# Several stages of a four-layer kernel joined across their borders, the diagonal cut of the attention moved from TensorE to GpSimd, and layer 3's first norm in tiles

### What is the reference?

```python
xn = layernorm(x)
# layer 0: v,k,g,q projections, g = sigmoid; a cumulative sum of k*v over the tokens
x = x + q * cumsum(k * v) * g + down(silu(gate(xn)) * up(xn))   # weights by a table of 16 values
# layer 1: 8 causal heads of 16, rotary; FFN of 1408 with int weights
x = x + attention1(xn) @ OUT_w.T + OUT_b + qffn(xn)
# layer 2: the kernel adds the one-token attention branch as xn @ (Wv Wo), and
# 64 experts (4 for each token, capacity 128) with a shared FFN
x = x + attention2(xn) + experts(xn) + shared(xn)
# layer 3: 16 causal heads of 32, rotary, and 16 heads with one shared key and value
x = x + attention3(xn) @ Wo.T + bo + attention4(xn)
```

### What was edited?

- Layer 1's first norm is computed inside layer 0's FFN; its buffers lie in those of layer 0's `xn`, and layer 1's first weights are fetched there too. The down products use six PSUM banks.
- The attention's mask products are gone from the score steps. GpSimd sets the cut elements of the exponentials to zero, two heads at a time, and the weighing waits for it.
- The clearing of attention 1's buffers is split: the part for the first block first, the rest beside the fetches, with GpSimd's as 4-byte elements.
- The output products of both attention stages are issued in the attention's own block. In layer 1's they stand together with layer 2's first norm and the product of its `wv` and `wo`, whose weights are fetched in the attention. Layer 2's shared weights come in four pieces.
- Layer 3's first norm is done for 128 tokens at a time as the experts' rows are fetched and summed, and its weight loads wait for the rows of two tiles.
- The buffer of zeros that clears `slots_x` is half as wide.

```diff
@@ -629,7 +645,8 @@
...
-    back = sb("x_back0", [P, 2, C, TB])
+    back = [xn[:, n, :].rearrange("p (c n) -> p c n", c=C) for n in range(2)]
+    next_norm.borrow(xn[:, 2:4, :])
@@ -657,10 +684,13 @@
...
             sp.wait_ge(saved.sem, 16 * NB)
+            grp.wait_filled(sp, 0, LAST - 1)
             for b in range(NB):
                 if b >= 2:
                     grp.wait_emptied(sp, 0, LAST + C * (b - 1) - 1)
-                sp.dma_start(back[:, b % 2, :, :], stash[:, :, b * TB:(b + 1) * TB]).then_inc(back_in[b % 2].sem, 16)
+                sp.dma_start(back[b % 2], stash[:, :, b * TB:(b + 1) * TB]).then_inc(back_in[b % 2].sem, 16)
+                if b == 1:
+                    load(sp, k, [(next_w[:, :, :, :], k.io["L1_w"])], first=True)
 
@@ -675,13 +705,16 @@
...
                 for oc in range(C):
-                    g = LAST + C * b + oc
-                    grp.wait_free(pe, 0, g)
+                    if (b, oc) == (1, 2):
+                        next_norm.tensor_mean(pe, 0)
+                    if (b, oc) == (2, 1):
+                        next_norm.tensor_var(pe, 0)
+                    wait_down_free(pe, C * b + oc)
...
-                        m = pe.matmul(k.ps[:, grp.bank(g), :], look.w_down[0:rows, j, oc * P:(oc + 1) * P],
+                        m = pe.matmul(k.ps[:, down_bank(C * b + oc), :], look.w_down[0:rows, j, oc * P:(oc + 1) * P],
                                       hidden(j, b)[0:rows, :], start=j == 0, stop=j == J0 - 1)
...
+            next_norm.scalar(act, 0)
...
+            grp.wait_emptied(pool, 0, LAST + C - 1)
+            next_norm.pool_x(pool, 0)
+            next_norm.pool_squares(pool, 0)
...
+                if b == 0:
+                    next_norm.vector_centre(dve, 0)
+                if b == 2:
+                    next_norm.vector_scale(dve, 0)
@@ -889,7 +930,8 @@
...
+        evacuated, cut = tally("evacuated"), tally("cut")
+        diagonal_steps = [s for s, (u, qb, j) in enumerate(steps) if j >= TPB * qb]
@@ -989,6 +1033,8 @@
...
+                if not whole:
+                    sp.wait_ge(ready_more.sem, NMORE)
                 fetch_keys_halves(0, slice(TB, T))
@@ -1014,6 +1061,8 @@
...
+                            pe.wait_ge(ready_more.sem, NMORE)
                         pe.wait_ge(qst_in[b % 2].sem, 64 * (b // 2 + 1))
@@ -1028,23 +1077,10 @@
...
-                def masks(s):
-
-                    u, qb, j = steps[s]
-                    if j < TPB * qb:
-                        return
-                    if s > 0:
-                        pe.wait_ge(exp_done.sem, 2 * s)
-                    at = span(s).start
-                    for g in range(G):
-                        pe.matmul(k.ps[:, g, at:at + P], k.ident_b[:, :], k.maskT_b[:, :],
-                                  start=True, stop=False, skip_group_check=True)
-
                 def score(s):
 
@@ -1057,7 +1093,7 @@
...
                         m = pe.matmul(k.ps[:, g, cols], kf[at:at + K_S, keys, j * P:(j + 1) * P],
-                                      qf[at:at + K_S, slot, cols], start=not diagonal, stop=not whole,
+                                      qf[at:at + K_S, slot, cols], start=True, stop=not whole,
                                       skip_group_check=True)
@@ -1071,6 +1107,8 @@
...
                     pe.wait_ge(exp_done.sem, 2 * s + 2)
+                    if s in diagonal_steps:
+                        pe.wait_ge(cut.sem, 2 * diagonal_steps.index(s) + 2)
@@ -1084,7 +1122,6 @@
...
-                masks(0)
                 for s in range(NS):
@@ -1094,9 +1131,9 @@
...
-                    if s + 1 < NS:
-                        masks(s + 1)
                 weigh(NS - 1)
+                pe.wait_ge(max_emptied.sem, NI)
+                finish.tensor(pe, evacuated, NBLOCKS)
 
@@ -1120,13 +1157,28 @@
...
+                finish.scalar(act)
 
             @block.gpsimd
             def _(pool):
                 if not whole:
-                    pool.memset(qst[64:128, :, :, :], 0.0).then_inc(ready.sem, 1)
-                    pool.memset(kst[64:128, :, :, :], 0.0).then_inc(ready.sem, 1)
-                finish.gpsimd(pool, o_raw, evacuated, NBLOCKS)
+                    pool.memset(kst[64:128, 0, :, 0:TB].bitcast(F32), 0.0).then_inc(ready.sem, 1)
+                    pool.memset(qst[64:128, :, :, :].bitcast(F32), 0.0).then_inc(ready.sem, 1)
+                    pool.memset(kst[64:128, 0, :, TB:T].bitcast(F32), 0.0).then_inc(ready_more.sem, 1)
+                    pool.memset(kst[64:128, 1, :, :].bitcast(F32), 0.0).then_inc(ready_more.sem, 1)
+                for s in range(NS):
+                    for pair in range(2 if s in diagonal_steps else 0):
+                        e = expT[:, s % 2, 2 * pair:2 * pair + 2, span(s).start:span(s).start + P]
+                        pool.wait_ge(exp_done.sem, 2 * s + pair + 1)
+                        pool.affine_select(out=e, in_=e, compare_op=ALU.is_ge, fill=0.0, base=0,
+                                           pattern=[[0, 2], [1, P]], channel_multiplier=-1).then_inc(cut.sem, 1)
+                    for g in range(G):
+                        if s - 1 - g in last_step:
+                            finish.gpsimd(pool, last_step.index(s - 1 - g), g, o_raw, evacuated)
+                for g in range(G):
+                    finish.gpsimd(pool, NBLOCKS - 1, g, o_raw, evacuated)
+                finish.close(pool, NBLOCKS)
+                finish.pool(pool)
 
@@ -1160,11 +1212,15 @@
...
 
+                LATER = 3 if whole else 3 + G - 1
                 if whole:
                     dve.memset(ones_b[:, :], 1.0).then_inc(ready.sem, 1)
                 else:
-                    dve.memset(kf[:, :, :], 1.0).then_inc(ready.sem, 1)
-                    dve.memset(qf[:, :, :], 0.0).then_inc(ready.sem, 1)
+                    dve.memset(kf[:, 0, 0:TB], 1.0).then_inc(ready.sem, 1)
+                    dve.memset(qf[:, 0, :], 0.0).then_inc(ready.sem, 1)
+                    dve.memset(kf[:, 0, TB:T], 1.0).then_inc(ready_more.sem, 1)
+                    dve.memset(qf[:, 1:SLOTS_B, :], 0.0).then_inc(ready_more.sem, 1)
+                    dve.memset(kf[:, 1, :], 1.0).then_inc(ready_more.sem, 1)
                 dve.wait_ge(ready.sem, NREADY)
                 for n in range(ahead):
@@ -1173,10 +1229,40 @@
...
+                            finish.vector(dve, last_step.index(s - LATER - part), part, o_raw, evacuated)
+                finish.first_adds(dve)
                 for part in range(finish.PARTS):
                     finish.vector(dve, NBLOCKS - 1, part, o_raw, evacuated)
+                finish.last_adds(dve)
...
+class Out:
...
+    def group(self, pe, b, oc):
+
+        n = C * b + oc
+        if n >= len(self.RING):
+            pe.wait_ge(self.joined.sem, n - len(self.RING) + 1)
+        project(pe, self.core.ps[:, self.RING[n % len(self.RING)], :],
+                lambda c: self.weights[:, c, oc * P:(oc + 1) * P],
+                lambda c: self.heads_out[:, c, b * TB:(b + 1) * TB], self.weights.shape[1])\
+            .then_inc(self.projected.sem, 1)
+
+    def add(self, dve, b):
+        for oc in range(C):
+            n = C * b + oc
+            xs = self.core.x[:, oc, b * TB:(b + 1) * TB]
+            dve.wait_ge(self.projected.sem, n + 1)
+            dve.scalar_tensor_tensor(xs, self.core.ps[:, self.RING[n % len(self.RING)], :], self.bias[:, oc:oc + 1], xs,
+                                     ALU.add, ALU.add).then_inc(self.joined.sem, 1)
...
 class MoveHeads:
...
+    def tensor(self, pe, evacuated, blocks):
+        pe.wait_ge(self.core.loaded.sem, self.core.loaded.base)
+        for b in range(NB):
+            if b == 2:
+                self.norm.tensor_mean(pe, 0)
+                pe.wait_ge(evacuated.sem, blocks)
+                self.combine(pe, 0)
+            if b == 3:
+                self.norm.tensor_var(pe, 0)
+            pe.wait_ge(self.divided.sem, b + 1)
+            for oc in range(C):
+                self.out.group(pe, b, oc)
+        self.combine(pe, 2)
+
+    def combine(self, pe, first):
+        for ic in range(first, first + 2):
+            if ic >= 2:
+                pe.wait_ge(self.copied.sem, ic - 1)
+            project(pe, self.core.ps[:, 4 + ic % 2, :], lambda c: self.wv[:, c, ic * P:(ic + 1) * P],
+                    lambda c: self.wo[:, c, :]).then_inc(self.combined.sem, 1)
+
+    def scalar(self, act):
+        self.norm.scalar_square(act, 0)
+        for ic in range(C):
+            act.wait_ge(self.combined.sem, ic + 1)
+            act.activation(self.wvo[:, ic, :], self.core.ps[:, 4 + ic % 2, :], ACT.Copy).then_inc(self.copied.sem, 1)
+            if ic == 1:
+                self.norm.scalar_root(act, 0)
+
+    def pool(self, pool):
+        pool.wait_ge(self.out.joined.sem, C)
+        self.norm.pool_x(pool, 0)
+        self.norm.pool_squares(pool, 0)
+
+    def first_adds(self, dve):
+        self.out.add(dve, 0)
+        self.out.add(dve, 1)
```

(209 more changed lines are left out.)

211 lines of the change are left out of this document (99 added, 112 removed).

### Where does the old version spend its time?

One profiled execution on the slowest core, in us unless ns is written; L12 is line 12 of the kernel. 1 busy time (PEld: TensorE's weight loads), 2 busy tenths in 40 slices (PEclk: granted clock), 3 DMA queues, 4 the chain that ended last, 5 costly groups with the idle time before them and its releaser, 6 DMA issues. The chain is left out here.

```text
span 4240.3 us, 50066 instructions
## 1 busy us (share of the span) xinstructions
PE 3885.4 (92%) x19748; PEld 1630.5 (38%) x19748; DVE 2055.6 (48%) x3982; ACT 1317.7 (31%) x1887; POOL 324.5 (8%) x338
## 2 busy tenths in 40 slices
PE   7999999699996987999988499988899999999998
PEld 3444444344442223444466244432233333333333
DVE  6665530322114763333122366646666666677661
ACT  4456630111111552111022122213344444444442
POOL 1100000100002011222100322100000000000000
PEclk8999999899997998999999699989999999999999
DMA  6010000200001202100299433231021010000001
GB/s 254 9 52 20 19 34 13 106 15 5 10 15 35 35 12 84 38 22 16 99 343 346 158 113 107 90 98 46 24 54 46 24 39 17 24 23 18 24 2 40
DMA packets 132078, 268.19 MB, mean 63 GB/s; under 512 B 19716, under 2 KB 63108, under 8 KB 129632
## 3 DMA queue, kind: packets, MB, share of 16 engines
q1 hardware_dynamic: 108192, 216.16, 15.8%
q0 software_dynamic: 12288, 28.21, 2.2%
q10 hardware_dynamic: 11392, 20.98, 1.3%
HBM read 181.57 MB, written 89.06 MB: 64 GB/s over the span
## 5 line engine op out<-in xcount | busy, mean ns | idle before, releaser
L1140 DVE TENSOR_REDUCE part_max<-ps 128x1 f32<-128x512 f32 (+2 forms) x1600 | 898.1, 603 | 467.1 <-PE ps L1027 460.1
L1118 ACT ACTIVATE expT<-ps 128x1024 f32<-128x1024 f32 (+3 forms) x800 | 673.0, 893 | 930.0 <-PE ps L1065 802.4
L1027 PE MATMUL ps<-kst,qst 128*128 128x512 bf16 (+4 forms) x1600 | 476.7, 360 | 51.9 <-DVE part_max L1140 39.2
L1059 PE MATMUL ps<-qf,kf 32*128 32x512 f32 (+3 forms) x3200 | 411.2, 584 | 21.3 <-ACT expT L1118 17.9
L283 PE MATMUL ps<-xn,wf 128*128 128x512 f32 x832 | 361.9, 596 | 10.7 <-DVE wf L1479 10.7
L283 PE MATMUL ps<-xn_all,w_ring 128*128 128x512 f32 (+1 forms) x704 | 302.4, 592 | 2.8 <-PEq L496 2.8
L1079 PE MATMUL ps<-expT,ones 128*32 128x512 f32 (+3 forms) x2560 | 292.2, 528 | 0.0
L419 ACT ACTIVATE cand<-bit,table,step 128x256 f32<-128x256 int32 x528 | 265.7, 587 | 14.0 <-DVE bit L435 14.0
L283 PE MATMUL ps<-xn_all,wa 128*128 128x512 f32 x512 | 230.5, 612 | 29.0 <-DVE qg L598 19.1
L1027 PEld LDWEIGHTS ps<-kst,qst 128*128 128x128 bf16 (+1 forms) x1600 | 133.9, 99 | 312.7 <-DVE part_max L1140 232.5
L283 PEld LDWEIGHTS ps<-xn,wf 128*128 128x128 f32 x832 | 158.8, 192 | 208.2 <-issue 197.3
(11 more groups left out here) (260 smaller groups left out, 4271.8 us busy)
## 6 DMA issues: line engine op xcount, KB each, us to landing
w_exp<-in_L_we SPq DMA_DIRECT2D x64, 768.0 KB, 5.2
slots_x<-zero SPq DMA_DIRECT2D x4, 4096.0 KB, 26.7
xe<-slots_x SPq DMA_DIRECT2D x64, 256.0 KB, 7.7
slots_y<-ye ACTq DMA_DIRECT2D x64, 256.0 KB, 6.6
qst<-q_p SPq DMA_DIRECT2D x128, 128.0 KB, 3.0
q_p<-halves SPq DMA_DIRECT2D x36, 256.0 KB, 2.9
idx<-in_L_idx SPq DMA_DIRECT2D x66, 128.0 KB, 2.0
wf<-in_L_wq SPq DMA_DIRECT2D x3, 2816.0 KB, 15.4
```

Of the source, the lines that this page charges most:

```text
L1027: pe.matmul(k.ps[:, bank, 0:width], qst[0:K_M, b % 2, g, i * P:(i + 1) * P], kst[0:K_M, keys, 0 if quads[u].shared else g, c * TB:c * TB + ...
L1059: m = pe.matmul(k.ps[:, g, cols], kf[at:at + K_S, keys, j * P:(j + 1) * P], qf[at:at + K_S, slot, cols], start=not diagonal, stop=not whol ...
L1118: act.activation(expT[:, s % 2, heads, span(s)], k.ps[:, heads, span(s)], ACT.Exp, scale=scale).then_inc(exp_done.sem, 1)
L1140: dve.tensor_reduce(part_max[:, b % 2, TPB * g + i, c:c + 1], k.ps[:, bank, 0:width], X_AXIS, ALU.max).then_inc(max_emptied.sem, 1)
```

### What were the times without the change?

| | before |
|---|---|
| median time | 4244.41 us |
| the profiled execution: time, span | 4242.03 us, 4240.3 us |
| mean granted clock of TensorE, as a share of full speed | 0.964 |
| TensorE busy with products | 3885.4 us, 92% |
| VectorE busy | 2055.6 us, 48% |
| ScalarE busy | 1317.7 us, 31% |
| GpSimd busy | 324.5 us, 8% |

### What was expected?

TensorE, busy for 92% of the span, was taken to set the time. Gains of 55 + 20 + 15 + 20 + 14 + 6 = 130 us from 4244.4 gave 4114 us, range 4085 to 4152.

### What happened to the run time?

Faster: a run takes 1.8% less time than it did.

The changed kernel takes 4171.61 us (median of 4 runs, 4169.33 to 4174.18) against 4246.32 us of the kernel before in the same comparison: a ratio of 0.9824, 95% interval 0.9807 to 0.9841. It is faster by 74.7 us; 130 us were forecast, and the time lies above the range's end of 4152 us.

The account below looks back on a forecast made before the run.

Parts of the forecast that it names:

- the price of the mask products: Score steps of both attentions: removing 640 mask products, 63.1 us by their row, was to gain 55 us net.
- layer 1's start: Border from layer 0's last down product: projections at about 746, widened weights the limit at about 773, not 794.9; 20 us.
- layer 3's start: Between the last expert and layer 3's projections: norm in tiles leaves about 10 of 23 us, fetches lose competing loads; 14 us.
- What VectorE takes back: Narrow steps of the attentions: VectorE's maxima take back some of the masks' gain, leaving 55 us.
- The strongest way to a slower kernel: Diagonal attention steps: GpSimd's cut reaches TensorE 1.3 us late in each, 208 us against 138 gained, 4314 us; chance of slower 0.02.
- Attention 1's end: Waits of 11.9 us before the output products, 5.6 for the mean and 4.7 for weights filled with products; about 20 us.
- its start: Attention 1's start: GpSimd's 13.75 us memset ahead of the awaited fetch shrinks to about 1 us; 15 us gained.
- the last output products: Kernel's end: the second wait of 6.3 us goes; 6 us gained.

Follow-up runs that it names:

- The four kernels of the experiments: Changed kernel with neither masks nor cut: 4169.78 us; masks back, no cut: 4199.07 us; short maxima with cut: 4090.30 us; short maxima with masks, no cut: 4128.22 us.

### Why was the prediction right in its direction and wrong in its size?

The forecast was 4114 us, 130 us faster; measured were 4171.61 us, 74.7 us faster. The direction held. The step that failed most is the price of the mask products; the next wait behind layer 1's start was not seen, layer 3's start lost time on the way to its norm, and a loss in layer 2 was not in the sum.

**The main cause: the mask products of the attentions were priced at their row's busy time.** They were put at the 63.1 us of their row; the 5.8 us that TensorE waited there were left to the scores, and 8 us were taken off for VectorE's maxima, which gave 55 us. The two attentions became 11.7 us shorter (289.2 to 291.2 us and 1351.6 to 1337.9 us). With the masks put back in the changed kernel and the cut on GpSimd taken out the attentions took 299.8 and 1351.5 us, so the swap is worth 22.2 us; the other 10.5 us were lost in attention 1 by the rest of the change, as told below. Two things make up the difference between 63 and 22:

- The price. Taking four mask products out of a step brought its scores forward by 0.22 us in the step looked at in both traces, not by the 0.39 us that the group's row gives. The row's time overlaps with its neighbours', and what follows doesn't move up by all of it. With VectorE's maxima shortened to 128 columns the swap was worth 36.2 us, 0.23 us in each of 160 steps. The starts in a timeline should have been read in place of one group's busy time.
- What VectorE takes back. With its full maxima 14.0 of these 36.2 us are gone: 8.1 us in attention 3 behind its first block, where the clock is full with and without the masks, 4.7 us in that first block, and 1.2 us in attention 1. The first block's share is mixed with the clock: with full maxima it took 58.3 us at a mean granted clock of 0.62 with the cut, and 55.0 us at 0.71 with the masks back. The forecast named this loss and gave it 8 us without a working. That this is what attention 3 lost at full clock is in part luck, and for the rest there was no term.

**The fear that GpSimd's cut would be late was unfounded.** The strongest way to a slower kernel was a cut 1.3 us late in each diagonal step. The selects took 0.41 us each, and TensorE waited 2.1 us for them in all. Without the cut the time was 4169.78 us, the same within the measurement.

**Attention 1's end, its start and the last output products held.** 23.1 us against 20, 14.6 against 15, 7.8 against 6. But attention 1 itself became 10.6 us longer by the rest of the change (299.8 us with the masks put back, 289.2 before). 4.9 us of it, 4.7 in the changed kernel, are the lead from its first product to its first exponential, which grew from 23.1 to 27.8 us, as the fetch of layer 2's weights that the change put there stands in the same queue ahead of the 8 KB of maxima that the scores need (5.9 us to landing in place of 1.4). The forecast took those weights to be free. 3.3 us are a longer stretch at the lower clock in the steps behind it (a mean granted clock of 0.67 in place of 0.81), and 2.3 us lie in the steps where VectorE now does its divisions.

**Layer 1's start brought 10.0 us of the 20.** The step that failed: that the FFN's first product would come at about 773 us, held up only by the widening of its weights behind the V tiles. The widening began at 780.16 and the product came at 786.30, as VectorE waited until 773.26 for the rotary factors, 512 KB fetched on ScalarE's queue beside layer 1's 8.6 MB on SyncE's (19.3 us to landing, 12.1 before). The norm in the layer ahead brought the projections to 749.57, near the 746 of the forecast, so the next wait in line set the end: the factors, which the forecast did not list. Issued 8.5 us earlier than before, they landed only 1.3 us earlier. From 758 to 772 us the two queues moved 258 and 260 packets, but 0.51 MB and 5.14 MB: the factors got one packet for each of the weights', and theirs are a tenth as large on average. The Trainium skill, page "DMA: Bandwidth & Descriptors", section "Queues, rings and completion order", says that each DMA engine works a queue's descriptors in ring order and takes turns between the queues it has work for. By that rule the late 8 KB in attention 1 are what one expects, and the trace agrees (5.9 us against 1.4). It agrees for the factors too: 258 packets beside 260.

**Layer 3's start brought 8.2 us of 14.** The norm in tiles did its part: from the last tile's sum to the projections it is 9.0 us, where it was 22.6 (the forecast had about 10 in place of 23). But the last sum ended 48.3 us after the last expert in place of 43.0. The fetches lost 1.0 us of that where the forecast had them win some: the weight loads begin after two tiles, and the next two turns came 10.9 and 11.3 us apart in place of 5.7. The other 4.3 us are VectorE's order of work: it now scales one tile and centres another before it sums the last one.

**Layer 2 became 6.3 us longer, which was not in the sum.** Its products are the same. In two stretches of it TensorE ran partly at the lower of its two clock levels, where before the whole stage had a mean granted clock of 1.00. The view by windows of the changed kernel (stretch, its length; busy time of the engines; granted clock, DMA):

```profile
1627.30:1637.30 10.00, 10.00 (x52) 9.28 (x53) 1.37 (x4) 2.67 (x5) 0.00 (x0) 0.66 0.95 309
1948.30:1957.30 9.00, 9.00 (x39) 7.28 (x39) 1.37 (x4) 3.67 (x5) 0.00 (x0) 0.62 0.00 0
```

At a mean of 0.66 over 10 us and 0.62 over 9 us they cost 3.4 us each, 6.8 us together, by an estimate from these two rows. The first lies at the layer's start: before, TensorE came back to full clock during the products of `wv` and `wo`, which then stood between the wait and the router; now the clock was lower in the router's own products (6.21 us where they took 3.76). In the second TensorE was busy throughout (9.00 of 9.00 us), and what set it off is open. The four kernels of the experiments have this border too and took 430.8 to 432.8 us there, so it belongs to the change and not to one execution.

**The experts' 4.0 us are luck as far as the forecast goes.** It had nothing for them, and the stage took between 239.2 and 249.2 us in kernels that leave it alone; why is open.

Not tried: the rotary factors issued ahead of layer 1's weights, and the 2 MB of layer 2's weights behind the first block's maxima. By an estimate from the two traces they would give some 10 and 4.7 us (the FFN's second third of weights, which it also needs, had landed at 770.4 us); that they would is argued here and not shown.

### What carries over to other kernels?

The busy time of a group of short, overlapping products is not what the kernel gains without them: read the start of the work before and behind it in a timeline, and ask which engine is next in the steps that get shorter. When work is pulled ahead over a border, list every transfer that the next stage's first steps wait for, small ones too: what was moved earlier, or beside them, may now stand in their way, and a transfer in small pieces gains little from a queue of its own beside one in large pieces.

### What was not expected of the hardware?

- Four bf16 products of 128 columns ahead of fp32 scores delayed these by 0.22 us, where their row said 0.39 us. With no maxima left, in the last block of attention 3, it was 0.33 us (scores at 4169.75 and 4172.26 before, 2.51 us apart, and at 4104.48 and 4106.66 after, 2.18 us apart).
- VectorE, busy for 49% of the span, held the attentions back: maxima of 128 columns in place of up to 512 (406.9 us of busy time in place of 897.4) made them 82.0 us shorter, part of it by a higher granted clock (0.62 to 0.84 in attention 3's first block).
- A GpSimd select over 128x256 fp32 took 0.41 us; a memset of 64x16384 bf16 took 13.75 us, and the same bytes as fp32 in three pieces 0.95, 2.65 and 3.51 us.
- A transfer of 8 KB behind 2 MB on its queue landed after 5.9 us, without them after 1.4.
- 512 KB on another queue beside 8.6 MB took 19.3 us: the two queues moved as many packets each (258 and 260 in 14 us), of 2 KB and of 20 KB on average.
